# Cross attention: the order of maximum, score, side and value products within a step

### What does this kernel compute?

```python
def _L0_xattn_ref(x_query, x_context, Wq, Wkv, Wp, bp, ln_g, ln_b):   # 16 heads of 8
    q = (x_query @ Wq).reshape(B, Nq, H, D).transpose(0, 2, 1, 3)
    kv = (x_context @ Wkv).reshape(B, Nc, 2, H, D)
    k = kv[:, :, 0].transpose(0, 2, 1, 3)
    v = kv[:, :, 1].transpose(0, 2, 1, 3)
    q = layernorm(q, ln_g, ln_b)
    k = layernorm(k, ln_g, ln_b)
    q = q * SCALE
    attn = jnp.einsum('bhqd,bhkd->bhqk', q, k)
    attn = jax.nn.softmax(attn, axis=-1)
    out = jnp.einsum('bhqk,bhkd->bhqd', attn, v)
    out = out.transpose(0, 2, 1, 3).reshape(B, Nq, H * D)
    return out @ Wp + bp

# in reference():
x = x + _L0_xattn_ref(_layernorm(x, axis=-1), ctx_1024, ...)
x = x + _L0_ffn_ref(_layernorm(x, axis=-1), ...)
```

### Which lines change?

Before, a step issued the scores, one unit, the values, a second unit, the side work, and a third unit where there is one. Now it issues one unit, the scores, all other units, the side work, and the values. Nothing is added or left out; the ring's order follows the order of issue.

```diff
@@ -818,7 +818,7 @@
             s, v = score_step(step), score_step(step - VLAG)
             scores = [("SCORES", s)] if s >= 0 else []
             values = [("VALUES", v)] if v >= 0 else []
-            return scores + units[0:1] + values + units[1:2] + side.get(step, []) + units[2:]
+            return units[0:1] + scores + units[1:] + side.get(step, []) + values
```

### What does the profiler show before the change?

The page is one execution under the profiler, slowest core; times in us unless marked ns, Lnnn a source line. Parts: engine busy times, 40 slices in busy tenths (PEclk is TensorE's granted clock), DMA queues, the critical chain, the costliest instruction groups (busy, mean ns, idle before and its releaser), DMA issues. The chain is left out here.

```text
span 409.4 us, 9567 instructions; the slowest of 8 cores (400.9 to 409.4 us)
## 1 busy us (share of the span) xinstructions
PE 357.8 (87%) x3068; PEld 170.3 (42%) x3068; DVE 241.3 (59%) x590; ACT 219.2 (54%) x358; POOL 69.3 (17%) x140
## 2 busy tenths in 40 slices
PE   0838987799999899999989999998998998998894
PEld 1317854335433333334433333435454544543342
DVE  0197774557798788888789799423738122422011
ACT  1344453533287688787677786795344246033344
POOL 4074000244000020000305124001001011200000
PEclk9997999879999999999999999999777579665577
DMA  7994222101222100000000000000000000000000
GB/s 204 264 323 142 101 105 107 73 2 25 94 106 108 77 2 2 2 1 2 2 2 2 2 2 2 2 2 0 2 0 2 1 2 1 2 0 2 0 1 27
DMA packets 6527, 18.36 MB, mean 45 GB/s; under 512 B 896, under 2 KB 3024, under 8 KB 6480
## 3 DMA queue, kind: packets, MB, share of 16 engines
q1 hardware_dynamic: 5984, 17.59, 12.9%
q10 hardware_dynamic: 496, 0.16, 0.2%
HBM read 15.84 MB, written 1.90 MB: 43 GB/s over the span
## 5 line engine op out<-in xcount | busy, mean ns | idle before, releaser
L1090 DVE TENSOR_REDUCE mpart<-ring 128x1 f32<-128x401 f32 x256 | 134.8, 570 | 28.2 <-PE ring L883 25.8
L1048 ACT ACTIVATE pT<-sT 128x1024 f32<-128x1024 f32 (+1 forms) x104 | 104.7, 1024 | 19.9 <-PE sT L899 18.3
L883 PE MATMUL ring<-Kst,Qu 64*128 64x401 f16 x256 | 77.1, 339 | 4.7 <-DVE mpart L1090 3.1
L914 PE MATMUL acc<-pT,v 128*9 128x256 f32 (+1 forms) x832 | 64.2, 381 | 0.0
L883 PEld LDWEIGHTS ring<-Kst,Qu 64*128 64x128 bf16 x256 | 22.7, 93 | 62.7 <-issue 57.5
L899 PE MATMUL sT<-Qs,Kst 64*128 64x256 bf16 (+1 forms) x416 | 46.1, 272 | 0.1
L1377 PE MATMUL lring<-l_masks,identb 128*128 128x128 bf16 x128 | 33.8, 264 | 0.0
L1659 DVE TENSOR_REDUCE c_nmax<-lring 128x2 f32<-128x256 f32 (+1 forms) x32 | 17.6, 556 | 26.0 <-PE lring L1377 25.6
L1374 PE MATMUL lring<-Qs,Kst 64*128 64x256 bf16 (+1 forms) x64 | 19.7, 308 | 6.6 <-ACT Qs L1548 6.6
L1556 ACT ACTIVATE Kst<-lring 128x512 f32<-128x512 f32 (+1 forms) x32 | 15.7, 490 | 18.0 <-PE lring L1377 17.8
L899 PEld LDWEIGHTS sT<-Qs,Kst 64*128 64x128 f16 (+1 forms) x416 | 17.4, 95 | 12.7 <-issue 8.9
(11 more groups left out here) (337 smaller groups left out, 491.8 us busy)
## 6 DMA issues: line engine op xcount, KB each, us to landing
Kst<-kscr SPq DMA_DIRECT2D x32, 200.1 KB
xnat<-in_x_rows_dram SPq DMA_DIRECT2D x4, 512.0 KB, 16.3
xcols<-in_x_cols_dram SPq DMA_DIRECT2D x4, 512.0 KB, 15.1
ctxT<-in_ctx_cols_dram SPq DMA_DIRECT2D x2, 800.5 KB, 10.9
kscr<-khl SPq DMA_DIRECT2D x4, 400.2 KB
cm<-in_const_mats_dram SPq DMA_DIRECT2D x1, 768.0 KB, 5.2
wt<-in_weights_dram SPq DMA_DIRECT2D x1, 576.0 KB, 14.4
wp<-in_wp_dram SPq DMA_DIRECT2D x2, 256.0 KB, 10.4
```

Of the source, the lines that this page charges most:

```text
L883: mm(bank("UNIT", n)[:, 0:UCOL], Qu[b][64 * o:64 * o + 64, 2 * q + i, P * half:P * half + P], keys.Kst[b][64 * o:64 * o + 64, 2 * q + i, 4 ...
L914: ins = mm(acc[32 * i:32 * i + HD + 1, 0:L], keys.v9[b][0:r, kt, 4 * q + i, :], pT[s % PBUF][0:r, i % 2, L * (i // 2):L * (i // 2) + L], s ...
L1048: activation(pT[s % PBUF][0:r, :, :], sT[s % 2][0:r, :, :], ACT.Exp).then_inc(exp_done, 1)
L1090: v.tensor_reduce(mpart[gr % 2][:, half, 2 * i + o, c:c + 1], bank("UNIT", n)[:, 0:UCOL], AX.X, ALU.max)\
```

### How fast was the old version?

| | before |
|---|---|
| time, median of 3 | 410.06 us (409.48 to 412.71) |
| profiled execution, its own time | 411.27 us |
| its span, slowest core | 409.4 us |
| TensorE busy | 357.8 us (87%) |
| VectorE busy | 241.3 us (59%) |
| ScalarE busy | 219.2 us (54%) |
| GpSimd busy | 69.3 us (17%) |
| TensorE clock of the die's median core | 0.892 and 0.894 |

### What happened to the run time?

New time over old: 1.0121, so slower.

| | before | changed |
|---|---|---|
| time, median | 410.84 us (409.48 to 412.71, 4 runs) | 415.53 us (414.72 to 416.72, 4 runs) |
| ratio | 1 | 1.0121, 95% interval 1.0075 to 1.0167 |
| profiled execution, its own time | 411.27 us | 416.72 us |
| its span, slowest core | 409.4 us | 414.8 us |
| TensorE, VectorE, ScalarE busy | 357.8, 241.3, 219.2 us | 351.3, 238.9, 219.7 us |

The changed kernel takes 1.2% longer. Timed again later, over ten runs, its ratio was 1.013 (1.0088 to 1.0172). No engine has more work; TensorE and VectorE are busy for less time in a longer span.

What follows compares the result with a forecast made beforehand. The prediction took TensorE and VectorE to alternate in setting the pace where the change acts. Its terms, about +1 us for gaps without units and +1.5 us for the copy, were written as +2 us, giving 412 us, range 405 to 420.

Steps and rivals of the forecast that it cites:

- Step one: Some 34 steps with units and TensorE side work: +0.2 us in each three-unit step, -0.15 in each two-unit step, about +1 us.
- Step two: ScalarE's accumulator copy waits for later values; the exponential behind moves 0.4 us, maybe half reaching TensorE, eight times: +1.5 us.

### Why was the prediction right on the time and wrong on the way?

The time predicted was 412 us with a range of 405 to 420; 415.53 was measured, inside the range and slower, as forecast. The rise was more than twice the one forecast: 4.7 us over the before of the same timing, where the forecast said 2. It fell into the outcome "slower by over 1%", which had a chance of 0.35 against 0.40 for "within 1%". The two terms of the forecast, 1 and 1.5 us, add up to 2.5, though the prediction wrote 2. The larger of them had the wrong mechanism, and the other came near for a wrong reason, so the range held in part by luck.

**The main cause.** The change moves the value products to the end of each step. In one step of each group ScalarE copies the finished accumulator, and in its own fixed order that copy stands ahead of the step's exponential and of the read of the step's side item. Where a side item that ScalarE reads stood in that step, its bank in the three-bank ring was read late: in the changed kernel ScalarE read a stack's bank 2.24 us after TensorE had begun to write it, against 1.10 us before. The third ring product behind it needs that bank, so TensorE waited (1.65 us for the stack, 1.3 us for a side item in the group before), and everything queued behind it with it. Such items stood in the copy step of the first two of eight groups; there the first two intervals between accumulator copies together grew from 42.3 us to at least 44.5. Moving the two side items to other steps (and a third to make room) returned the two intervals to 42.2 us and took the pipeline, measured from the first to the last exponential, from 168.7 or more back to 166.2 to 166.4 us (165.6 before the change). The same move in the kernel before gained nothing in that stretch (165.9 to 166.1), though its two intervals fell by 0.5 us. Moving the copy behind the exponential on ScalarE, with TensorE's order left as changed, brought the stretch back to 166.5 to 166.6 us on seven of eight cores. And value products put last in the copy steps alone, with the rest of the kernel before left as it was, made it as slow as the changed one (ratio 1.0138).

**Step one, gaps without units: near in size, but from a wrong count.** The forecast said that side work and values side by side leave about 1 us without a unit; that a side item in a three-unit step must wait some 0.3 us for the first unit of its own step; and that saved breaks in two-unit steps nearly balance this, for +1 us in all. The trace shows the wait for the unit: 0.34 us ahead of a stack in a three-unit step. VectorE's waits for units became fewer and longer (24 with 19.9 us instead of 41 with 15.1), and mostly stayed so with the held bank gone: with the side items moved, 24 with 17.3 us in the changed kernel and 42 with 15.4 in the kernel before. But the pipeline lost little by it: 166.3 us against 165.6, or against 166.0 with the same items moved in the kernel before, so 0.3 to 0.7 us over all groups, in which late copies have a part too. The count behind the forecast does not hold. The kernel's schedule has 30 steps with units, scores, values and side work on TensorE, 10 of three units and 20 of two, and not 34 in equal halves. At the forecast's own prices, +0.2 and -0.15 us, that makes -1 us and not +1. No run tells the two prices apart.

**Step two, the copy: this one failed.** The forecast had the exponential move by 0.4 us in each of eight groups, with half of it reaching TensorE: +1.5 us. The copy's wait for values did grow, from 0.92 to 1.70 us with the second group's stack. But in the six groups without such a side item late copies cost little: the five intervals between their copies grew by 0.6 us in sum (106.2 to 106.8, core 1), and 0.5 of it came back when the copy was put behind the exponential. That the two score buffers and three probability buffers absorb a late exponential is a likely reason, not tested by itself. They do not absorb any delay: with value products put last in the copy steps of the kernel before, where most of these copies waited about 0.7 to 1.8 us longer than before, the same five intervals grew by 1.7 us. What the forecast left out is that ScalarE reads the side item behind the copy and the exponential, so that the delay reaches TensorE through the ring's bank. It had counted the bank as taken, but not asked who frees it and when. The loss was in two groups and not in eight, and it was larger: at least 2.2 us in the two intervals, where 0.4 would have been their share of 1.5.

**What was not counted: TensorE's clock.** On some cores of the changed kernel the clock fell behind the wait for the held bank, and these two intervals took a further 1.0 to 1.5 us. Core 0 (columns: stretch, its length, busy us and instructions of TensorE, weight load, VectorE, ScalarE, GpSimd, then the granted clock):

```profile
152.00:155.00 3.00, 2.62 (x33) 0.99 (x26) 2.43 (x5) 1.26 (x2) 0.00 (x0) 1.00 0.02 5
155.00:156.70 1.70, 0.14 (x3) 0.00 (x0) 1.06 (x2) 1.70 (x4) 0.00 (x0) 1.00 0.00 0
156.70:158.90 2.20, 2.11 (x12) 0.64 (x12) 0.00 (x0) 1.44 (x3) 0.00 (x0) 0.52 0.00 0
158.90:160.00 1.10, 1.10 (x11) 0.53 (x7) 0.49 (x1) 0.19 (x2) 0.72 (x1) 0.50 0.00 0
160.00:163.00 3.00, 2.79 (x34) 1.10 (x33) 2.40 (x6) 2.56 (x4) 0.00 (x0) 0.97 0.00 0
```

TensorE worked 0.14 us of 1.70, and the granted clock then stood at 0.52 and 0.50, which is the lower of its two levels (1.2 GHz), until about 160 us. In that time the denominator's two products took 1.19 us where core 1, with the same wait and a clock of 1.00, took 0.67:

```profile
156.79 1.19 PE L961 MATMUL ring<-accS,cm 128*128 128x256 f32 x2 [1.65 <-ACT Qu L1019]
157.92 1.04 PE L914 MATMUL acc<-pT,v 128*9 128x256 f32 x8
```

The second interval between copies is 21.4 us on this core and 20.3 on core 1. Four cores of the first profile and five of the second lost time in this way, in the first or the second interval. With the side items moved, no core did in the profiled execution. The Trainium skill, "TensorE: Matmul & The Clock Gate", section "What's actually happening", says that the clock is passed at full or half rate by how busy the engine has been recently; the trace of core 0 agrees, with 1.00 ahead of the wait and about 0.5 behind it. On core 1 the clock stayed at 1.00. The kernel before is not free of such falls: on one of its cores the clock stood at 0.50 for some 6.5 us later in the loop, which is why its stretch was 168.4 us there and 165.6 on the others.

**What stays open.** From the first unit to the first exponential the changed kernel takes 29.7 us, and before 29.0 on six cores (31.9 on two). Every run with the changed order in those steps shows 29.6 or 29.7, so this 0.7 us belongs to the order there, but no run tells which part. Together with the 0.7 us left in the stretch it makes 1.4 us, and with the side items moved the kernel still took 0.65% (0.24 to 1.06%) longer than before, some 2.7 us (1.0 to 4.4): consistent, but not resolved. The run with the copy behind the exponential regained most of the stretch, and the span of its median core, median over the runs, was 2.5 us above before (407.5 against 405.0). That of the changed kernel was 6.5 above when timed again (412.0 against 405.5, on another chip), but had been 409.3 in its first timing, so that this gain has no firm size. The time ratio with the copy moved, 1.0105, fell little. The time is that of the slowest core, and the part behind the last exponential differed between 126.3 and 133.8 us over the cores of that run; that this hid the gain is likely, not shown. Nor is the moved side item a test of the bank alone: without the item ahead of them the values come earlier too, and the copy waits 0.97 us instead of 1.70.

### What carries over to other kernels?

Where engines share a small ring in one order of issue, ask of each bank who frees it, and what stands ahead of that reader in its own engine's queue: a product moved later on one engine can hold up a copy on another, and the wait comes back through a bank that has nothing to do with it. Most of the price fell where three things met (here the copy step, a side item, and a third product right behind), so look for the place in the trace and not for an average over all steps. Here moving the bystander was a cure: taking the side items out of such steps returned about 2.5 us of the 3.2 that the pipeline had lost on cores whose clock held, and in the profiled execution all of the clock's share.

### What did the runs show of the hardware?

A TensorE pause of some 1.7 us in a loop that was otherwise busy was followed by the half clock for about 3.3 us (156.7 to 160.0) on core 0, and by no change of clock on core 1 after the same pause. One cause thus gave two lengths of the same interval, 21.4 and 20.3 us, within one execution.

The length of a single pause did not decide it. A wait of 0.34 us ahead of a stack on core 0, with a clock of 1.00 around it, left no such mark. But on core 6 of the kernel before a wait of 0.59 us for a unit's reduction was followed by the half clock until about 243 us. The first line below is the wait; the others give, as above, stretch, length, busy us and instructions of five engines, then the granted clock:

```profile
236.07 0.33 PE L883 MATMUL ring<-Kst,Qu 64*128 64x401 f16 x1 [0.59 <-DVE mpart L1090]
```

```profile
235.50:236.00 0.50, 0.00 (x0) 0.00 (x0) 0.50 (x2) 0.50 (x1) 0.00 (x0) 1.00 0.00 0
236.00:236.50 0.50, 0.43 (x5) 0.21 (x9) 0.50 (x2) 0.50 (x2) 0.00 (x0) 0.97 0.00 0
236.50:237.00 0.50, 0.50 (x8) 0.00 (x0) 0.50 (x2) 0.50 (x1) 0.00 (x0) 0.50 0.00 0
```

On core 1 of the same execution the same wait of 0.59 us left the clock at 1.00. The interval between copies took 24.39 us on core 6 and 21.58 on the seven others. With value products put last in the copy steps of the kernel before, one core of eight fell to 0.50 from about 221.5 to 225 us after waits of 0.16 to 0.30 us only. The Trainium skill, "TensorE: Matmul & The Clock Gate", section "A second HAM failure mode: psum-queue depth-cycling", tells of a kernel whose micro-idles between groups, as it cycled through banks, made the clock swing. These two falls agree with it, each on one core of eight; on the other cores the same waits left the clock at 1.00.
